# A second block with its own job order, queries first, and a new order of the head

**Profiler page.** How to read it: one execution, slowest core, us unless ns; L and a number is a source line. 1 busy time by engine, 2 the same in 40 slices (tenths; PEclk the granted TensorE clock), 3 DMA queues, 4 the chain that set the end, 5 groups by cost and what they waited for, 6 DMA issues and landing times.

```text
span 2016.8 us, 42689 instructions; the slowest of 8 cores (2006.3 to 2016.8 us)
## 1 busy us (share of the span) xinstructions
PE 1838.1 (91%) x16095; PEld 865.3 (43%) x16196; DVE 1128.0 (56%) x1738; ACT 1404.4 (70%) x1471; POOL 136.8 (7%) x118
## 2 busy tenths in 40 slices
PE   2778876799999999999999999999999999999999
PEld 1444442344444444444444444444444444444444
DVE  7988755644356554554456545545555535444562
ACT  2798884667777777777767777777777777776231
POOL 3523100000001000000001000100000000000000
PEclk9988997889999999999999999999999999999999
DMA  9999997432241223432332233132343232223332
GB/s 300 269 325 320 306 305 217 157 74 48 69 107 61 59 48 80 110 95 48 79 110 85 55 65 84 64 93 48 74 116 95 48 79 53 54 48 76 84 75 65
DMA packets 236456, 229.50 MB, mean 114 GB/s; under 512 B 204384, under 2 KB 204640, under 8 KB 228192
## 3 DMA queue, kind: packets, MB, share of 16 engines
q1 hardware_dynamic: 236256, 226.76, 41.1%
HBM read 139.70 MB, written 36.70 MB: 87 GB/s over the span
## 4 chain that ended last, share of the span: by engine, by line
PE 63%; ACT 10%; DVE 9%; issue 8%; DMA 7%; SPq 1%; POOL 0%; DVEq 0%; ACTq 0%; POOLq 0%
PE PA L834 16%; PE PA L848 12%; PE PS L727 10%; PE PV L743 9%; ACT P L891 6%; PE PA L821 4%; PE PA L799 4%; ACT H L899 2%; PE PS L848 2%; ACT L877 2%; PE PS L834 2%; DMA W<-w1t 1%; DMA scr_wo<-W 1%; DMA HT<-w2t 1%; DMA scr_x<-HT 1%
## 5 line engine op out<-in xcount | busy, mean ns | idle before, releaser
L891 ACT ACTIVATE P<-PS,s_nbnd 128x1024 bf16<-128x1024 f32 x1024 | 1079.6, 1113 | 345.8 <-PE PS L727 344.4
L834 PE MATMUL PA<-W,YB 128*128 128x512 fp8e4 x1808 | 463.4, 384 | 5.8 <-DVE H L1231 3.9
L848 PE MATMUL PA<-W,HT 128*128 128x512 fp8e4 x1792 | 436.6, 380 | 0.0
L727 PE MATMUL PS<-QB,K 64*128 64x512 bf16 x2048 | 341.1, 389 | 74.1 <-ACT P L891 70.4
L743 PEld LDWEIGHTS PV<-V,P 128*128 128x128 bf16 x8192 | 320.8, 99 | 159.7 <-issue 62.3
L743 PE MATMUL PV<-V,P 128*128 128x65 bf16 x8192 | 351.3, 195 | 16.1 <-DVE AO L1070 14.8
L1231 DVE TENSOR_SCALAR H<-PA,s_c 128x512 f32<-128x512 f32 x216 | 161.5, 750 | 299.4 <-PE PA L834 299.4
L848 PEld LDWEIGHTS PA<-W,HT 128*128 128x128 bf16 x1792 | 153.5, 98 | 198.7 <-issue 54.9
L834 PEld LDWEIGHTS PA<-W,YB 128*128 128x128 bf16 x1808 | 148.3, 98 | 207.7 <-issue 88.0
L727 PEld LDWEIGHTS PS<-QB,K 64*128 64x128 bf16 x2048 | 73.7, 94 | 295.7 <-issue 289.9
L1043 POOL TENSOR_TENSOR XQ<-XS 128x1024 f32<-128x1024 f32 x32 | 67.5, 2110 | 1248.0 <-DVE XS L1162 1216.7
(11 more groups left out here) (170 smaller groups left out, 1280.7 us busy)
## 6 DMA issues: line engine op xcount, KB each, us to landing
X<-x SPq DMA_DIRECT2D x52, 512.0 KB, 5.3
W<-w1t SPq DMA_DIRECT2D x18, 1024.0 KB, 18.3
W<-w2t SPq DMA_DIRECT2D x16, 1024.0 KB, 18.2
y<-X SPq DMA_DIRECT2D x32, 512.0 KB, 3.0
WR<-scr_wo SPq DMA_DIRECT2D x7, 2048.0 KB, 8.0
WR<-scr_wq SPq DMA_DIRECT2D x6, 2048.0 KB, 10.2
H<-w1t SPq DMA_DIRECT2D x8, 1024.0 KB, 20.6
scr_ao<-AO SPq DMA_DIRECT2D x8, 1024.0 KB, 6.8
```

Of the source, the lines that this page charges most:

```text
L727: ins = q.matmul(out=PS[:, i % 2, 512 * r:512 * r + 512], lhsT=K[64 * r:64 * r + 64, s, pr, 128 * kt:128 * kt + 128], rhs=QBc[p % 2][64 * ...
L834: ins = q.matmul(out=o, lhsT=YT[:, c], rhs=W1[:, c, 512 * n:512 * n + 512], start=(c == 0), stop=(c == 7))
L848: ins = q.matmul(out=o, lhsT=HTc[T >= DIRECT and T % 2][:, c], rhs=W2[:, c, 512 * h:512 * h + 512], start=(c == 0), stop=(c == 31))
L891: q.activation(out=P[:, i % 4], in_=PS[:, i % 2], func=AF.Exp, bias=nbnd[:, 0:1], scale=0.125).then_inc(sems["EXP"], 1)
```

**Old kernel.**

| what | value |
|---|---|
| time, median of 3 runs | 2015.61 us (2014.72 to 2018.76) |
| the profiled execution's own time | 2018.68 us |
| its span on the slowest core (core 4) | 2016.8 us |
| spans of the eight cores | 2006.3 to 2016.8 us |
| TensorE matmuls busy | 1838.1 us (91%) |
| ScalarE busy | 1404.4 us (70%) |
| VectorE busy | 1128.0 us (56%) |
| GpSimd busy | 136.8 us (7%) |
| TensorE on the chain that ended last | 63% of the span |

**Computes.**

```python
# x: 16 x 2048 x 1024; 16 heads of 64, 4 groups of keys and values
def _bitlinear(x, w):
    return jnp.einsum('bsi,oi->bso', _quant_act(x), _quant_weight(w))
...
q = _layernorm((xn @ Wq) by head); k, v = split(xn @ Wkv); k = _layernorm(k by head)
dots = jnp.einsum('bghqd,bgkd->bghqk', qg, k) * scale
attn = jax.nn.softmax(dots, axis=-1)
x = x + attention @ Wout
h = jax.nn.gelu(_bitlinear(_layernorm(x), w1), approximate=False)   # hidden 4096
x = x + _bitlinear(h, w2)
# _quant_weight: s = mean(|w|); clip(round(w / s), -1, 1) * s
# _quant_act: 127 / max(|row|), round, clip, scale back
```

**Modification.** In the second block (p = 1) the jobs get a list of their own: the third block's queries (Q 8 to 11) come first, made with the query weights that the head left in WR; then the output weights are loaded (WRO 1) and WO, F1 and F2 follow for the same tiles as before. The read of the output weights in the head (WRO 0) and the read of the query weights in the second block (WRQ 1) are gone. W2's conversions are spread over 26 double steps in place of 16. The lists of the head are new for all engines: sixteen x tiles and the weights of keys and queries are loaded first, the statistics of four tiles are taken before the key weights are prepared, and the first S stands after KV10 in place of KV11.

```diff
-STAGE = {1: 0, 2: 4, 3: 8, 4: 12, 5: 16, 6: 20}
+STAGE = {2: 4, 3: 8, 4: 12, 5: 16, 6: 20}
...
     "pe": """
-        XT0.0 XT0.1 XT0.2 XT0.3 KV0 KV1 KV2 Q0.0 KV3 Q0.1 XT1.0 Q1.0 XT1.1 Q1.1 XT1.2 XT1.3 KV4 Q2.0 KV5 Q2.1
-        KV6 Q3.0 XT2.0 KV7 XT2.1 Q3.1 XT2.2 QT0 XT2.3 KT0 QT1 KV8 QT2 KV9 KT1 KV10 XT3.0 KV11 XT3.1 QT3 XT3.2
-        XT3.3 S S S PV S PV S PV KV12 S KV13 S KV14 KT2 S PV PV KV15 S PV S PV XT4.0 PV XT4.1 S PV XT4.2 S PV
...
+        XT0.0 XT0.1 XT0.2 XT0.3 KV0 KV1 KV2 KV3 XT1.0 XT1.1 XT1.2 XT1.3 Q0.0 Q0.1 Q1.0 Q1.1 XT2.0 XT2.1 XT2.2
+        XT2.3 Q2.0 QT0 Q2.1 KV4 Q3.0 KV5 Q3.1 KV6 QT1 KV7 KT0 XT3.0 XT3.1 XT3.2 QT2 XT3.3 KV8 QT3 KV9 KT1
+        KV10 S KV11 S S PV KV12 S KV13 KT2 S PV S KV14 S KV15 PV S PV XT4.0 PV XT4.1 PV S PV XT4.2 S PV XT4.3
...
     "dve": """
-        BN0 BND0 WKC0 BN1 WKC1 BN2 WQM0 BN3 BNE0 WQM1 NM0 BN4 XN2 WQM2 BN5 XTE0.2 WQM3 BN6 KVE1 BN7 KRD0 KRD1
...
+        BN0 BN1 BN2 BN3 BND0 NM0 WKC0 BNE0 WKC1 BN4 XTE0.3 BN5 BN6 WQM0 BN7 WQM1 NM1 WQM2 XN4 WQM3 BN8 XTE1.3
...
     "sp": """
-        LK0 CONST0 SG0 LK1 SG1 LK2 SG2 LK3 SG3 LK4 SG4 LK5 SG5 LK6 SG6 LK7 SG7 LK8 SG8 LK9 SG10 LK10 SG11
...
-        SG48 SG49 SG50 SG51 SG52 SG53 SG54 WQS0 SG55 SG56 SG57 SPL7 WRO0 SH1 SH7 SH0 SH3 SH2
+        LK0 LK1 LK2 LK3 CONST0 SG0 SG1 LK4 LK5 LK6 LK7 SG2 SG3 SG4 SG5 LK8 LK9 LK10 LK11 LK12 LK13 LK14 LK15
...
+        SG50 SG51 SG52 LXT1 SG53 SG54 WQS0 SG55 SG56 SG57 SPL7 SH7 SH1 SH2 SH0 SH3
...
         if p == 1:
-            jobs += [(0.0, put, "sp", "LX", 0), (0.0, put, "sp", "LX", 1), (0.0, lao, 0), (0.0, lao, 1), gap(4.0)]
-        if p < NB:
+            put("sp", "LXT", 2)
+            jobs += [gap(5.0)] + Q(8) + Q(9) + [(0.6, qt, 8)] + Q(10) + [(0.6, qt, 9)] + Q(11)
+            jobs += [(0.0, put, "sp", "WRO", 1), (0.0, put, "sp", "LX", 0), (0.0, put, "sp", "LX", 1)]
+            jobs += [(0.6, qt, 10), gap(3.0), (0.6, qt, 11), (0.0, lao, 0), (0.0, lao, 1), gap(4.0)]
+            jobs += WO(0) + [gap(2.0)] + WO(1) + [(0.0, ytd, 0), gap(3.0)] + F1(0)
+            jobs += [(0.0, ytd, 1), (0.0, lao, 2), gap(1.0)] + F1(1)[:8] + htd2(0) + WO(2) + F1(1)[8:]
+            jobs += [(0.0, lao, 3)] + F2(0)[:8] + [(0.0, ytd, 2)] + F2(0)[8:] + htd2(1)
+            jobs += WO(3) + F1(2) + F2(1)[:8] + [(0.0, ytd, 3)] + F2(1)[8:] + htd2(2)
+        elif p < NB:
...
-            if stream < 16:
+            if stream < 16 and (stream + 1) * 13 <= 8 * (k + 1):
                 refill(stream)
...
-            mid = spent if k == 0 else (spent + granted) / 2
+            mid = spent if k == 0 else granted if k % 8 == 1 else (spent + granted) / 2
...
-                    if p < 2:
+                    if p < 3:
                         pe.wait_ge("WQC", 3)
```

More of the change, by code:

```diff
@@ L45 @@
     "pe": """
-        XT0.0 XT0.1 XT0.2 XT0.3 KV0 KV1 KV2 Q0.0 KV3 Q0.1 XT1.0 Q1.0 XT1.1 Q1.1 XT1.2 XT1.3 KV4 Q2.0 KV5 Q2.1
-        KV6 Q3.0 XT2.0 KV7 XT2.1 Q3.1 XT2.2 QT0 XT2.3 KT0 QT1 KV8 QT2 KV9 KT1 KV10 XT3.0 KV11 XT3.1 QT3 XT3.2
-        XT3.3 S S S PV S PV S PV KV12 S KV13 S KV14 KT2 S PV PV KV15 S PV S PV XT4.0 PV XT4.1 S PV XT4.2 S PV
-        PV XT4.3 KT3 PV KV16 S KV17 S PV S KV18 S PV KV19 S PV S PV S PV XT5.0 S PV XT5.1 S PV S PV S PV S PV
-        S PV XT5.2 XT5.3 S PV S PV S PV S PV KV20 S PV S PV KV21 S PV S PV KV22 S PV S KV23 S XT6.0 S PV
@@ L51 @@
[L51 to L55, removed]
@@ L56 @@
-        S PV QT7 S PV S PV S PV S PV S PV S PV S PV S PV S PV S PV S PV S PV S PV S PV S PV S PV S PV S PV S
+        XT0.0 XT0.1 XT0.2 XT0.3 KV0 KV1 KV2 KV3 XT1.0 XT1.1 XT1.2 XT1.3 Q0.0 Q0.1 Q1.0 Q1.1 XT2.0 XT2.1 XT2.2
+        XT2.3 Q2.0 QT0 Q2.1 KV4 Q3.0 KV5 Q3.1 KV6 QT1 KV7 KT0 XT3.0 XT3.1 XT3.2 QT2 XT3.3 KV8 QT3 KV9 KT1
+        KV10 S KV11 S S PV KV12 S KV13 KT2 S PV S KV14 S KV15 PV S PV XT4.0 PV XT4.1 PV S PV XT4.2 S PV XT4.3
+        S PV KV16 KT3 S PV PV KV17 S PV S KV18 S PV KV19 S PV S PV S PV S S XT5.0 PV S PV XT5.1 S PV PV S PV
@@ new lines @@
+        S PV S PV S PV XT5.2 XT5.3 S PV KT4 S PV KV20 S PV S PV KV21 S PV KV22 S PV S PV KV23 S PV S WS1 S S
+        XT6.0 PV S PV PV PV S PV S PV S PV S PV XT6.1 XT6.2 S PV XT6.3 S PV KT5 KV24 S PV S PV KV25 S PV S PV
+        KV26 S PV S PV KV27 S PV S PV S PV S PV S PV S PV KT6 S PV S PV S PV S PV S PV S PV S PV S PV S PV S
+        PV S PV S PV S PV S PV S PV S PV S PV S PV WS0 S PV S PV XT7.0 S PV XT7.1 S PV S PV S PV S PV S PV
+        XT7.2 XT7.3 S PV KV28 S PV S PV KV29 S PV S PV KV30 S PV S PV KV31 S PV S PV S PV S PV S PV S PV Q4.0
@@ L57 @@
+        S PV S PV Q4.1 S PV S Q5.0 S PV S PV Q5.1 S PV S PV KT7 S PV Q6.0 S PV S PV Q6.1 S PV S PV Q7.0 S PV
+        S PV Q7.1 S PV S PV QT4 S PV PV S PV S S PV PV QT5 S PV S PV S PV QT6 S PV QT7 S PV S PV S PV S PV S
         PV S PV S PV S PV
@@ L59 @@
     "act": """
[L60 to L69, removed]
@@ L70 @@
-        EXP EXP EXP EXP EXP EXP EXP EXP EXP EXP EXP EXP EXP EXP EXP
+        RX0 BNA0 XN2 XTE0.0 XTE0.1 XTE0.2 KVE0 KVE1 KVE2 RX1 KVE3 XN6 XN5 XN7 XTE1.0 XTE1.1 XTE1.2 QE0.0 RX2
+        QE0.1 XN10 QE1.0 XN8 RQ0 XTE2.0 XTE2.2 XTE2.3 RQ1 RK0 WOC0 WOC1 RX3 QE3.0 RQ2 KVE5 XN12 WOC2 KVE7 RQ3
+        XTE3.0 RK1 XTE3.3 WA1.0 WA1.1 WOC3 KVE9 KVE10 WA1.2 EXP RX4 RK2 EXP XN16 EXP XN18 EXP KVE13 EXP WA1.6
+        EXP WA1.4 EXP XTE4.0 EXP RK3 EXP XTE4.3 EXP RX5 EXP KVE16 EXP WA1.11 EXP XN20 EXP KVE18 EXP KVE19 EXP
@@ new lines @@
+        EXP EXP EXP EXP EXP EXP EXP EXP RK4 EXP XTE5.2 EXP RX6 EXP EXP XN25 EXP KVE20 EXP KVE21 EXP KVE22 EXP
+        EXP KVE23 EXP EXP EXP EXP EXP EXP EXP RK5 EXP EXP XTE6.2 EXP EXP WA0.9 EXP EXP KVE25 EXP EXP KVE26
+        EXP EXP KVE27 EXP EXP RK6 EXP EXP EXP EXP EXP EXP RX7 EXP EXP XN30 EXP EXP EXP EXP EXP EXP EXP EXP
+        EXP EXP EXP EXP EXP EXP EXP EXP EXP EXP EXP EXP XTE7.1 EXP XTE7.3 EXP EXP KVE28 EXP EXP KVE29 EXP EXP
+        KVE30 EXP EXP KVE31 EXP EXP EXP RK7 EXP EXP EXP QE4.0 EXP EXP QE4.1 EXP EXP QE5.0 EXP EXP RQ4 EXP EXP
@@ L71 @@
+        EXP RQ5 EXP EXP QE6.1 EXP EXP QE7.0 EXP RQ6 EXP EXP EXP EXP EXP RQ7 EXP EXP EXP EXP EXP EXP EXP EXP
+        EXP EXP EXP EXP EXP EXP
     """,
     "dve": """
-        BN0 BND0 WKC0 BN1 WKC1 BN2 WQM0 BN3 BNE0 WQM1 NM0 BN4 XN2 WQM2 BN5 XTE0.2 WQM3 BN6 KVE1 BN7 KRD0 KRD1
-        NM1 XN7 XN5 KRD2 BN8 QE0.1 XTE1.0 KRD3 QE1.0 QRD0 BN9 XTE1.2 XTE1.3 QN0 BN10 QRD1 KRD4 QE2.0 BN11 QN1
-        NM2 KRD5 XN8 XN11 BN12 XTE2.0 QRD2 KVE7 BN13 XTE2.2 QN2 QRD3 BN14 KRD6 QTE0 KRD7 KTE0 QN3 BN15 QTE1
-        NM3 XN13 XN12 QTE2 BN16 KRD8 KTE1 XTE3.0 KRD9 BN17 QTE3 XTE3.3 KRD10 WA1.7 KRD11 BN18 WA1.2 BN19
@@ L77 @@
[L77 to L81, removed]
@@ L82 @@
-        WSE0 WT0.0 KTE7 WT0.1 WT0.2 WT0.3 WT0.4 WT0.5 QRD4 WT0.6 NRM4 WT0.7 QN4 WT0.8 QRD5 WT0.9 QE6.1 WT0.10
-        QN5 QRD6 WT0.11 QN6 WT0.12 QTE4 NRM5 WT0.13 QRD7 QTE5 WT0.14 QN7 QTE6 WT0.15 QTE7 NRM6
+        BN0 BN1 BN2 BN3 BND0 NM0 WKC0 BNE0 WKC1 BN4 XTE0.3 BN5 BN6 WQM0 BN7 WQM1 NM1 WQM2 XN4 WQM3 BN8 XTE1.3
+        BN9 KRD0 BN10 KRD1 BN11 KRD2 BN12 NM2 BN13 QRD0 QE1.1 BN14 QN0 XTE2.1 QRD1 KRD3 QE2.0 QN1 QE2.1 BN15
+        KVE4 QTE0 QRD2 NM3 KRD4 XN15 XN13 QE3.1 KRD5 QN2 KVE6 QRD3 KRD6 QTE1 KRD7 QN3 XTE3.2 XTE3.1 QTE2 KTE0
@@ new lines @@
+        BN16 BN17 KVE8 QTE3 KRD8 KTE1 KRD9 BN18 BN19 KVE11 KRD10 BN20 KRD11 BN21 NM4 BN22 XN17 KVE12 WA1.5
+        KRD12 KTE2 KRD13 WA1.3 KVE14 KVE15 KRD14 WA1.7 KRD15 XTE4.1 XTE4.2 BN23 BN24 WA1.8 KTE3 BN25 NM5
+        KVE17 XN22 WA1.9 WA1.12 KRD16 KRD17 WA1.10 NRM0 WA1.13 BN26 KRD18 KRD19 XTE5.1 XTE5.0 BN27 XTE5.3
+        WA1.14 NM6 KTE4 XN26 WA0.1 WA1.15 KRD20 KRD21 WA0.2 KRD22 WA0.0 NRM1 WA0.3 BN28 KRD23 WSE1 XTE6.0
+        XTE6.1 BN29 XTE6.3 BN30 KTE5 KVE24 KRD24 WA0.7 KRD25 WA0.4 NRM2 WA0.5 KRD26 KRD27 WA0.8 WA0.6 BN31
@@ L84 @@
+        KTE6 WA0.15 NM7 XN28 XN31 WA0.10 WA0.13 NRM3 WA0.14 WA0.11 WA0.12 WSE0 WT0.0 WT0.1 XTE7.0 NRM4 XTE7.2
+        WT0.2 WT0.3 WT0.4 KRD28 WT0.5 KRD29 WT0.6 KRD30 WT0.7 WT0.8 KRD31 WT0.9 WT0.10 WT0.11 NRM5 WT0.12
+        QRD4 QE5.1 QN4 KTE7 QRD5 QE6.0 QN5 WT0.13 WT0.14 QRD6 WT0.15 QE7.1 QN6 QRD7 NRM6 QTE4 QN7 QTE5 QTE6
+        QTE7
     """,
     "pool": """
-        ONES0 WQC0 WQC1 WQC2 WQC3 KSQ0 KSQ1 KSQ2 XN4 KSQ3 QSQ0 QSQ1 KN0 KN1 KN2 KN3 KSQ4 KSQ5 XN9 QSQ2 KSQ6
-        KSQ7 QSQ3 KN4 KN5 KN6 KN7 XN14 KSQ8 KSQ9 KSQ10 KSQ11 KN8 KN9 KN10 KN11 KSQ12 KSQ13 XN19 KSQ14 XN16
@@ L88 @@
-        KSQ15 KN12 KN13 KN14 KN15 KSQ16 KSQ17 KSQ18 XN20 KSQ19 XN25 KN16 KN17 KN18 KN19 KSQ20 KSQ21 KSQ22
-        KSQ23 KN20 KN21 KN22 KN23 KSQ24 KSQ25 XN30 XN31 KSQ26 KSQ27 KN24 KN25 KN26 KN27 KSQ28 KSQ29 KSQ30
-        KSQ31 KN28 KN29 KN30 KN31 QSQ4 QSQ5 QSQ6 QSQ7
+        ONES0 XN3 XN0 XN1 KSQ0 KSQ1 WQC0 WQC1 WQC2 WQC3 KSQ2 KSQ3 QSQ0 XN9 XN11 QSQ1 KN0 KN1 KN2 QSQ2 KSQ4
+        KN3 XN14 KSQ5 QSQ3 KSQ6 KSQ7 KN4 KN5 KN6 KN7 KSQ8 KSQ9 KSQ10 KSQ11 KN8 KN9 XN19 KN10 KN11 KSQ12 KSQ13
+        KSQ14 KSQ15 KN12 KN13 KN14 KN15 KSQ16 XN21 XN23 KSQ17 KSQ18 KSQ19 KN16 KN17 KN18 KN19 XN24 XN27 KSQ20
@@ L91 @@
+        KSQ21 KSQ22 KSQ23 KN20 KN21 KN22 KN23 KSQ24 KSQ25 KSQ26 KSQ27 KN24 KN25 KN26 KN27 XN29 KSQ28 KSQ29
```

(25 more changed lines are left out.)

**Effect.** The edit hardly moved the run time (-0.19%).

The changed kernel takes 2012.16 us against 2015.49 us before, medians of 20 runs each; ratio 0.9981, 95% interval 0.9973 to 0.9988. By the medians it is 3.3 us faster (0.2%) where 27 us were forecast. Executions in which the cores of a die ran at a lower clock, five of 20 after and one before, are left out of the ratio.

A forecast was written before the change was run, and what follows sets the result against it. The prediction held the matrix engine nearly always busy past 500 us, so earlier savings reach the end one to one, with transfers limiting the head. Terms 9 + 5 + 8 + 5 = 27 us gave 1989 us, between 1970 and 2010.

The forecast's parts named there:

- 9 in the head: Head, up to 310 us: about 9 us of the early start kept at the head's end.
- 13 in the second block: Second block: a net 5 us for the wait for transposed attention rows plus 8 us for fewer eviction stalls.
- 5 behind it: Later blocks: granted jobs ahead of a unit's first product with the values save 5 of 14.8 us accumulator waits.
- loading x first starts attention 10 us sooner: Head: x tiles and key and query weights load first, so the first score matmul comes some 10 us sooner.
- transfers limit the rest: Head, up to 310 us: transfers busy 93 and 95% of the time; W1's second copy must still be read and converted.
- The 2 MB load that left the head: Head: one output-weights load, 12.7 us to landing, goes; worth about 6.5 us at 310 GB/s.
- a net 5: Second block: 10.7 us wait for transposed attention rows, weighed against queries waiting for their rows; net 5 us saved.
- the 8 us: Second block: W2's conversions thinned out, so fewer stalls of evictions behind conversions; 8 us saved.

**Why the prediction was wrong.**

The measured gain is small because two real gains, 7.0 us at the end of the head (the first block) and 6.3 us in the third to eighth block, were eaten by a second block that grew from 235.8 to 245.4 us. The growth is waiting: averaged over the eight cores, TensorE's waits in that block went from 40.9 to 51.1 us, its matmuls from 195.3 to 194.7. The forecast was 27 us: 9 in the head, 13 in the second block, 5 behind it.

**The head: near in size, by luck.** The forecast said that loading x first starts attention 10 us sooner, that transfers limit the rest, and that 9 us are left. The block's end came 7.0 us sooner, but not by these terms. The first scores came only 3.7 us sooner (100.8 to 97.1 us, means of the cores): the wait for the first rows fell by 17.2 us, from 36.5 to 19.3, but TensorE's other waits ahead of the first scores grew from 12.0 to 25.2 us (slowest core of each), among them two new ones of 6.6 and 6.0. The 2 MB load that left the head was put at 6.5 us; with it back in the new head, the head ended 2.2 us later. Transfers were as busy as before between 102 and 310 us (95%). Where the rest of the 7.0 us comes from, no run separates.

**The second block: the step that failed.** The forecast gave 13 us here: a net 5 because the wait for transposed attention rows goes, 8 because VectorE's read-outs meet fewer conversions of W2. Neither came, and for the 8 us the forecast had no measured row. The wait stayed, 10.4 us after 10.7 (slowest cores): the transposes use the buffer of the queries, so they start only when the last queries are normalised (at 348.53 us on core 0, 0.1 us after that), and they then stood beside other loads. Thinning the conversions was worth nothing in this order: with the old pace put back alone, the block took 245.9 us. And the main error: the forecast looked at what the new order takes off TensorE's queue, not at how soon each job's own input is ready where it now stands. TensorE takes its jobs in the listed order, and attention stands in the same queue. The third block's queries now come back to back, so their transposes wait for a chain through VectorE, GpSimd and ScalarE, 12.6 us in all on core 0 where it was 1.7: in one case the transpose stood 5.43 us, and the exponentials stopped for 5.96 us with it. And the queries, which before lay between the steps of the first tile's feed-forward chain, are no longer there to fill it: TensorE waits 11.6 us for transposed input, where it did not wait before, and 8.0 us for the hidden rows' buffer after 4.9 (core 0).

The Trainium skill, "PSUM — Partial Sum Buffer", section "Engine vs sequencer instructions", says that ScalarE, VectorE and GpSimd work strictly first in, first out and that matmuls start and end in program order. The trace agrees: the attention products behind that transpose began 0.8 us after it, at 342.72 us, though the exponentials that they use were done at 335.69 us, 7.0 us earlier.

**What shows that.** With the second block's old list and pace put back on the new head, the block took 236.1 us and the kernel 2005.78 us, ratio 0.9951: list and pace together cost 9.3 us, and the head has no part in it; the pace alone, as said, changed nothing. With the same list and order, but 11 units more of pure attention (a unit is the plan's price of four matmuls of a job) ahead of the four query transposes, the block took 226.5 us, 18.9 less, and the kernel 1995.33 us, ratio 0.9909; of the 18.9 us, 16.2 were waits and 2.7 faster matmuls. With more attention (30 units) only ahead of the first projection and the first two feed-forward products, it took 233.9 us. So the order as such was no loss, and with it the block can be 9.3 us shorter than before; the jobs stood too soon after the work that makes their inputs. Both additions together gave 232.9 us, a smaller gain than the better one alone. Of the 6.4 us between these two, 1.9 are waits and 4.2 slower matmuls at a granted clock of 0.90 in place of 0.94; what lowered the clock is open.

**The strongest rival.** Spreading W2's conversions over 26 double steps keeps W2's loads in the issuing queue longer, and the first tile's transposed input did stand behind them: the wait fell from 11.6 to 2.0 us with the old pace. The block stayed at 245.9 us, since waits for queries and exponentials grew (all waits together 50.3 us after 51.1). A wait that goes and leaves the time as it was had not been the limit. Slower matmuls are no rival for the loss either: averaged over the cores they took 194.7 us in the second block after and 195.3 before. How much of the queries' waits W2's conversions make, which stand ahead of them in VectorE's queue, no run shows.

**The later blocks: right.** The forecast counted 5 us from the line that puts all granted jobs ahead of a unit's first product with the values. Alone, it shortened those blocks by 6.5 us (1307.5 to 1301.0), and the waits for the accumulators, 7.4 us there on core 0, were gone. So here mechanism and size both held. That one line alone gave 2006.63 us, ratio 0.9959, more than the whole change.

**What to carry to other kernels.**

When a job moves ahead in an in-order queue, ask first when its input is ready at the new place, and second what its old place loses: a job that only seems to be in the way may be what fills another chain's latency. Work that shares its queue with a steady stream needs as many stream steps ahead of it as its input's chain takes, or the stream stands still too. Don't read the price of a wait from its length alone; add up all waits of the stretch. Here a wait that fell by 9.6 us came back in others and the block stayed as it was, while taking 9.4 us from the first waits of a chain took, on balance, some 4 us more from the others, and that core's block became 14.3 us shorter.

**What the runs showed of the hardware.**

The granted clock in the first 102 us was 0.85 after against 0.98 before, with matmuls busy 56.8 and 51.9 us (slowest core of each; over all cores 0.83 to 0.92 against 0.95 to 0.98). Matmuls began sooner there, with 12.6 us of them in the first 40 us after and 3.5 before. More of the stretch ran at the lower of the two levels, 1.2 in place of 2.4 GHz, so a part of the early start was spent on slower matmuls.

The two first transposes of attention rows held the queue that issues transfers for 8.8 and 4.6 us on core 1 of the changed kernel, for 1.3 and 2.5 us on core 4 of the kernel before (3.6 to 8.8 and 1.3 to 2.9 us over all cores). In the changed kernel a 2 MB load of weights (14.0 us to landing), loads of x and two chunks of W2 had been issued within the 8 us ahead of them. No run took these loads away, so that they are the cause is only likely.
